# A macaron block on one core: the second expert stage finishes its rows and scatters them straight to the output

## The chip, the cores and the metric

The kernel runs on one core of a Trainium2 chip. Its engines are TensorE (PE, with its weight loads PEld), VectorE (DVE), ScalarE (ACT), GpSimd (POOL) and SyncE (SP), which issues DMAs. The metric is the time of one execution on the device in microseconds (us), as a median over runs; less is better.

## The reference

The input is x, 4 sequences of 1024 tokens with 256 features, all float32. Three layers follow each other, each with a residual:

```
x = x + 0.5 * ffn(layernorm(x))      # mixture of 8 experts, the best one for each token
x = x + attention(layernorm(x))      # 16 heads, causal
x = x + 0.5 * ffn(layernorm(x))      # the same mixture, the same weights

ffn:  logits = tokens @ Wr + br;  probs = softmax(logits);  e = argmax(probs)
      out = (relu(tokens @ W1[e] + b1[e]) @ W2[e] + b2[e]) * probs[e]
```

The expert's hidden width is 512. The change lies in the second mixture and in what follows it. For a token, the last layer's result is x + gate * y, where y is the expert's row with its second bias, and gate is 0.5 times the largest probability.

## The kernel before, in words

`stages` runs one block of instructions after another: `constants`, the first mixture, attention (`hand_over`, `project`, `attend`), the second mixture and `combine_out`. At the end of each block all engines wait for each other. A mixture is a call of `route` and one of `experts`, with a layer number 0 or 1. The residual x (128 partitions x 32 blocks x 256) stays in SBUF throughout.

`route` normalises the tokens, one sequence of eight 128-token blocks at a time: VectorE measures them (line 299), normalises them into the one buffer `xn` (line 317), SyncE stores `xn` to the DRAM tensor `xn_tok` (line 225), and TensorE turns it and computes the logits. The next sequence is normalised once the stores of the one before have landed (line 315). SyncE's queue also loads the expert weights, 2 MB for each two experts (line 220), into buffers from which GpSimd forms the remainders that float32r rounding leaves (line 448). In layer 1 the order on SyncE is: weights of experts 0 and 1, both stores of sequence 0, and then for each further sequence its two stores and the weights of two more experts.

Then VectorE picks each token's expert and its `gate` (line 368), and computes for each token a position in a list sorted by expert, where each expert's share is rounded up to blocks of 128. There are 39 such slot blocks. VectorE writes for each token marks of its slot block (`at_block`, lines 406 and 410; GpSimd makes the third, line 459) and of its row in it (`at_row`, four instructions, line 416). TensorE multiplies the two, 32 products into `slots_ps` (line 514), which says for each slot which token it holds. From this VectorE makes `slot_token` (the row to fetch) and `slot_out` (the row to write; a slot without a token gets a row of its own beyond the 4096 tokens).

`experts` runs over the 39 slot blocks. GpSimd fetches: it copies one column of `slot_token` (line 588, in `copy_token`), waits for its own copy and issues a gather of 128 rows from `xn_tok` (line 597). Four row buffers are used, four blocks ahead. TensorE turns the rows (line 744); ScalarE rounds them, VectorE forms the remainder (line 676, `rest_of_x`); TensorE multiplies with W1 (`up`), ScalarE copies, TensorE turns (line 761), VectorE adds the bias and clips (line 696), ScalarE rounds (line 644), VectorE forms the remainder in two halves (line 705), and TensorE multiplies with W2 (`down_high`, `down_rest`) into one of two PSUM tiles `y_ps`. VectorE adds the second bias into one of two buffers `y_rows` (line 685, `add_b2`), after the scatter from that buffer two blocks earlier has landed. GpSimd then copies a column of `slot_out` and scatters the 128 rows to the DRAM tensor `y_tok` (line 605, `send`). The order on GpSimd is written out: four gathers, then for each block j a gather of block j+4 and the scatter of block j, and at the end the scatters that are left. The gather of block j+4 waits for TensorE's turning of block j.

`combine_out` loads `y_tok` in four parts of 1 MB (line 1595, SyncE), computes x + gate * y in 32 instructions of VectorE (line 1604) and stores the result in four parts (line 1612, ScalarE's queue).

Of the kernel before, what the change touches and what calls it, by code (L numbers as in the profile page):

```python
# [15 lines left out]
P = 128  # L16
# [31 lines left out]
AHEAD = 16  # L48
# [62 lines left out]
def route(nc, k, layer):  # L111

    first = layer == 0
    with ExitStack() as ctx, nc.Block() as block:
# [43 lines left out]
        unused = sb("unused", [P, SLOT_BLOCKS])  # L158
        slot_f = sb("slot_f", [P, SLOT_BLOCKS])
# [11 lines left out]
        past = sb("past", [P, SLOT_BLOCKS, E])  # L171

# [4 lines left out]
        slots_ps = ps("slots_ps", [P, MARKS, SLOT_BLOCKS])  # L177
# [7 lines left out]
        xn_out = sem("xn_out")  # L185
        turned_made = sem("turned_made")
# [20 lines left out]
        @block.sync  # L207
        def _(sp):
            if first:
                sp.dma_start(b1_rows[:], k.b1_rows).then_inc(small_in, 16)  # L210
            def load_weights(b):

                for u in range(2):
                    for n in range(WEIGHT_PARTS):
                        slot = u * WEIGHT_PARTS + n
                        if not isinstance(b, int):

                            sp.wait_ge(rest_made, b * 2 * WEIGHT_PARTS + (slot + 1 - 2 * WEIGHT_PARTS))
                        src = weight_part(k.w1_dram, k.w2_dram, b * 2 + u, n)
                        sp.dma_start(raw[slot][:].rearrange("p (c n) -> p c n", c=src.shape[1]), src).then_inc(raw_in[u], 16)  # L220

            def store(b):
                for h in range(HALVES):
                    sp.wait_ge(xn_made, b * SEQ_BLOCKS + (h + 1) * HB)
                    sp.dma_start(k.xn_rows[bass.ds(b * SEQ_BLOCKS + h * HB, HB), :, :].rearrange("i p d -> p i d"),
                                 xn[:, h * HB:(h + 1) * HB, :]).then_inc(xn_out, 16)
# [9 lines left out]
            sp.wait_ge(xn_out, 16 * B * HALVES)  # L236

# [39 lines left out]
        def _(dve):  # L277
# [90 lines left out]
            ordered(nc.vector.tensor_scalar(k.gate[:], k.gate[:], 0.5, None, ALU.mult))  # L368

# [26 lines left out]
            for n in range(WEIGHT_PARTS):  # L396
                dve.wait_ge(raw_in[1], E // 2 * WEIGHT_PARTS * 16)
                if first:
# [13 lines left out]
                                    ALU.mult).then_inc(at_made, 1)  # L412
            dve.wait_ge(slot_block_made, 1)
# [22 lines left out]
            ordered(nc.vector.tensor_tensor(k.slot_out[:], unused[:], slot_f[:], ALU.add))  # L436

# [26 lines left out]
        def _(pe):  # L464
# [46 lines left out]
            for j in range(BLOCKS):  # L511
                if j % SEQ_BLOCKS == 0:
                    pe.wait_ge(at_made, j // SEQ_BLOCKS + 2)
                last = nc.tensor.matmul(slots_ps[:], at_row[:, j, :], at_block[:, j, :, :],
                                        start=(j == 0), stop=(j == BLOCKS - 1))
# [3 lines left out]
def mixture(nc, k, layer):  # L519
    with ExitStack() as ctx:  # L520
        k.w1_rest = ctx.enter_context(nc.sbuf_tensor(f"w1_rest_{layer}", [P, E * KD, HID], F32R))
        k.w2_rest = ctx.enter_context(nc.sbuf_tensor(f"w2_rest_{layer}", [P, E * KH, D], F32R))
        route(nc, k, layer)
        experts(nc, k, layer)


def experts(nc, k, layer):

    with ExitStack() as ctx, nc.Block() as block:
# [10 lines left out]
        x_rows = [sb(f"x_rows{u}", [P, D]) for u in range(AHEAD)]  # L540
# [7 lines left out]
        y_rows = [sb(f"y_rows{u}", [P, D]) for u in range(2)]  # L548
        b2 = sb("b2", [P, E, D])
        x_token = [sb(f"x_token{u}", [P, 1], I32) for u in range(AHEAD)]  # L550
        y_token = [sb(f"y_token{u}", [P, 1], I32) for u in range(2)]
# [7 lines left out]
        x_in = [sem(f"slot_x_in{u}") for u in range(AHEAD)]  # L559
# [13 lines left out]
        y_out = [sem(f"y_out{u}") for u in range(2)]  # L573
        PAIRS = SLOT_BLOCKS // 2
# [10 lines left out]
        def _(pool):  # L585
# [6 lines left out]
            def fetch(j, u, n, fresh=False):  # L592
                if not fresh:
                    pool.wait_ge(x_turned, j - (AHEAD - 1))
# [3 lines left out]
                    out=x_rows[u][:], out_offset=None, in_=k.xn_tok,  # L598
                    in_offset=bass.IndirectOffsetOnAxis(ap=x_token[u][:], axis=0)).then_inc(x_in[u], 16)

            def send(j, u, n):
# [3 lines left out]
                nc.gpsimd.indirect_dma_start(  # L605
                    out=k.y_tok, out_offset=bass.IndirectOffsetOnAxis(ap=y_token[u][:], axis=0),
                    in_=y_rows[u][:], in_offset=None).then_inc(y_out[u], 16)

            for j in range(AHEAD):
                fetch(j, j, j + 1, fresh=True)  # L610
            TURNS = (SLOT_BLOCKS - AHEAD) // AHEAD
            with pool.Fori(0, TURNS) as i:
                for u in range(AHEAD):
                    j = i * AHEAD + u
                    fetch(j + AHEAD, u, j * 2 + (AHEAD + 1))
                    send(j, u % 2, j * 2 + (AHEAD + 2))
            for j in range(TURNS * AHEAD, SLOT_BLOCKS):
                more = j + AHEAD < SLOT_BLOCKS
                if more:
                    fetch(j + AHEAD, j % AHEAD, j * 2 + (AHEAD + 1))  # L620
                send(j, j % 2, j * 2 + (AHEAD + 2) if more else SLOT_BLOCKS + j + 1)
            pool.wait_ge(y_out[0], 16 * (PAIRS + 1))
            pool.wait_ge(y_out[1], 16 * PAIRS)
# [44 lines left out]
        def _(dve):  # L668
# [9 lines left out]
            def add_b2(j, n, pair):  # L678
                e, u = dve.snap(expert[n], min_val=0, max_val=E - 1), n % 2
                if isinstance(j, int) and j < 2:  # L680
                    dve.wait_ge(b2_in, 16)
                else:
                    dve.wait_ge(y_out[u], 16 * pair)
                dve.wait_ge(y_made, j + 1)
                nc.vector.tensor_tensor(y_rows[u][:], y_ps[u][:],
                                        b2[:, bass.ds(e, 1), :].rearrange("p a d -> p (a d)"),
                                        ALU.add).then_inc(y_copied, 1)

            def activate(j, n, pair=0, more=True):

                e, u = dve.snap(expert[n], min_val=0, max_val=E - 1), n % 2
# [9 lines left out]
                if not (isinstance(j, int) and j == 0):  # L701
                    add_b2(j - 1, (n - 1) % AHEAD, pair)
# [10 lines left out]
            for j in range(3):  # L713
                activate(j, j % AHEAD)
            TURNS = (LAST - 4) // STEP
            with dve.Fori(0, TURNS) as i:
                for n in range(3, 3 + STEP):
                    activate(i * STEP + n, n % AHEAD, i * (STEP // 2) + (n - 1) // 2)
            for j in range(3 + TURNS * STEP, SLOT_BLOCKS):
                activate(j, j % AHEAD, (j - 1) // 2, more=j + 2 < SLOT_BLOCKS)  # L720
            add_b2(LAST, LAST % AHEAD, LAST // 2)

        @block.tensor
        def _(pe):
# [58 lines left out]
            def both(j, n, times):  # L783

                before, after = (n - 1) % AHEAD, (n + 1) % AHEAD
                up(j, n)
                find_expert(j + 1, after)
                turn_x(j + 1, after, times)
# [10 lines left out]
            for j in range(1, 3):  # L799
                both(j, j, (j + 1) // AHEAD + 1)  # L800
            TURNS = (LAST - 3) // STEP
            with pe.Fori(0, TURNS) as i:
                for n in range(3, 3 + STEP):
                    both(i * STEP + n, n % AHEAD, i * (STEP // AHEAD) + (1 + (n + 1) // AHEAD))
            for j in range(3 + TURNS * STEP, LAST):
                both(j, j % AHEAD, (j + 1) // AHEAD + 1)
# [777 lines left out]
def combine_out(nc, k):  # L1584

    with ExitStack() as ctx, nc.Block() as block:  # L1586
        y = [ctx.enter_context(nc.sbuf_tensor(f"y_back{s}", [P, SEQ_BLOCKS, D], F32)) for s in range(B)]
        y_in = [nc.alloc_semaphore(f"y_in{s}") for s in range(B)]
        added = nc.alloc_semaphore("y_added")
        out_done = nc.alloc_semaphore("out_done")  # L1590

        @block.sync
        def _(sp):
            for s in range(B):
                sp.dma_start(y[s][:], k.y_rows[s * SEQ_BLOCKS:(s + 1) * SEQ_BLOCKS, :, :]  # L1595
                             .rearrange("i p d -> p i d")).then_inc(y_in[s], 16)

        @block.vector
        def _(dve):
            for s in range(B):  # L1600
                dve.wait_ge(y_in[s], 16)
                for j in range(SEQ_BLOCKS):
                    row = k.x[:, s * SEQ_BLOCKS + j, :]
                    nc.vector.scalar_tensor_tensor(  # L1604
                        row, y[s][:, j, :], k.gate[:, s * SEQ_BLOCKS + j:s * SEQ_BLOCKS + j + 1], row,
                        ALU.mult, ALU.add).then_inc(added, 1)

        @block.scalar
        def _(act):
            for s in range(B):  # L1610
                act.wait_ge(added, SEQ_BLOCKS * (s + 1))
                act.dma_start(k.out_rows[s * SEQ_BLOCKS:(s + 1) * SEQ_BLOCKS, :, :].rearrange("i p d -> p i d"),
                              k.x[:, s * SEQ_BLOCKS:(s + 1) * SEQ_BLOCKS, :]).then_inc(out_done, 16)
            act.wait_ge(out_done, 16 * B)


def stages(nc, k):
# [7 lines left out]
    combine_out(nc, k)  # L1625


def common(nc, ctx, ins):
# [21 lines left out]
    k.slot_out = sb("slot_out", [P, SLOT_BLOCKS], I32)  # L1650
    k.block_index = sb("block_index", [P, BLOCKS], I32)
# [19 lines left out]
    k.out_rows = ins["out"].rearrange("b (i p) d -> (b i) p d", p=P)  # L1671
# [37 lines left out]
```

## Time and profile before

| what | us |
|---|---|
| median of 3 runs | 1240.12 (1236.19 to 1240.14) |
| the profiled execution's own time | 1239.26 |
| its span, first to last instruction | 1237.2 |
| second routing stage, about | 953 to 1030 |
| second expert stage, about | 1030 to 1211 |
| combining stage, about | 1211 to 1237 |

Over the span TensorE is busy 80%, VectorE 72%, ScalarE 45% and GpSimd 34%; the granted TensorE clock is 0.914 of full speed on average. These shares are averages over stages that have different limits, so the change is to be read from the last three stages. In the rows below, a time in brackets behind an instruction is the idle time of its engine before it, with what ended it.

### The profile page before, as it was taken

The page shows a single profiled execution, that of the slowest core. Times are in us where ns is not written, and L with a number is a line of the kernel's source. Part 1 is how long each engine was busy: PE and PEld are TensorE (multiplying, and loading weights), DVE is VectorE, ACT ScalarE, POOL GpSimd, SP SyncE. Part 2 cuts the span into 40 slices and gives each one's busy share as a digit, 9 for nine tenths or more (in the row PEclk, how much of TensorE's full clock was granted, in tenths as well). Part 3 has the DMA queues.
Part 4 walks back from the last instruction along what each step waited for, and adds up shares of the span by engine and source line. Part 5 has one row for each costly group of instructions (what it writes and reads, how often), then busy time and mean ns, then how long its engine had stood idle before and what let it go on. Part 6 is the DMA issues. An engine that isn't in the chain of part 4 may idle for free. (4 is left out here: it accounts for less than half of the span.)

```text
span 1237.2 us, 22919 instructions
## 1 busy us (share of the span) xinstructions
PE 995.4 (80%) x6549; PEld 596.4 (48%) x6550; DVE 886.1 (72%) x2171; ACT 553.2 (45%) x913; POOL 426.7 (34%) x682
## 2 busy tenths in 40 slices
PE   4519999927886699999999999999986526999960
PEld 2218787726764234444444444444423315777750
DVE  6775666637898588887888788888824885666644
ACT  3514444315543456654666456654663212444420
POOL 2744655533333122221222112212221653666640
PEclk9659999968998799999999999999998866999995
DMA  8712222232874944441454344440000732222118
GB/s 293 227 32 87 64 64 67 60 110 107 285 248 182 170 76 70 71 70 27 63 71 70 50 68 70 70 70 19 19 2 27 257 124 64 66 62 65 62 49 271
DMA packets 91202, 121.58 MB, mean 98 GB/s; under 512 B 11088, under 2 KB 61296, under 8 KB 90864
## 3 DMA queue, kind: packets, MB, share of 16 engines
q1 hardware_dynamic: 78640, 95.85, 32.7%
q0 software_dynamic: 7488, 20.46, 5.4%
q10 hardware_dynamic: 4992, 4.22, 1.0%
q8 instruction: 46, 0.75, 0.3%
q14 instruction: 36, 0.29, 0.1%
HBM read 76.32 MB, written 43.78 MB: 97 GB/s over the span
## 5 line engine op out<-in xcount | busy, mean ns | idle before, releaser
L853 DVE TENSOR_REDUCE top_scores<-side 128x1 f32<-128x128 f32 x720 | 359.6, 551 | 75.3 <-PE side L847 58.7
L1379 ACT ACTIVATE p_v<-s_ps 128x1024 f32<-128x1024 f32 (+3 forms) x384 | 300.5, 814 | 223.0 <-PE s_ps L1548 220.9
L1362 POOL TENSOR_SCALAR_AFFINE_SELECT p_v<-p_v 128x256 f32<-128x256 f32 x256 | 103.6, 408 | 439.0 <-ACT p_v L1379 438.7
L843 PE MATMUL side<-k,q 96*128 96x128 bf16 x720 | 217.1, 330 | 20.3 <-DVE top_scores L853 8.9
L1548 PE MATMUL s_ps<-q,k 99*128 99x512 bf16 (+3 forms) x768 | 188.7, 329 | 7.0 <-ACT p_v L1379 3.5
L1533 PE MATMUL sum_ps<-p_v,v 128*32 128x512 f32 (+3 forms) x1536 | 165.4, 502 | 1.6 <-POOL p_v L1362 1.5
L843 PEld LDWEIGHTS side<-k,q 96*128 96x128 bf16 x720 | 67.7, 96 | 190.7 <-DVE top_scores L853 145.0
L644 ACT CAST h_high<-h_cols 128x256 fp32r<-128x256 f32 x156 | 63.4, 407 | 155.4 <-DVE h_cols L696 144.8
L696 DVE TENSOR_SCALAR h_cols<-h_cols_ps,b_t 128x128 f32<-128x128 f32 x312 | 88.0, 344 | 61.8 <-PE h_cols_ps L761 61.7
L847 PE MATMUL side<-mask,ident_bf 128*128 128x128 bf16 x480 | 104.7, 221 | 0.0
L597 POOL DMA_INDIRECT x_rows<-xn_tok,x_token x78 | 78.3, 1003 | 63.9 <-POOL x_token L588 56.5
L605 POOL DMA_INDIRECT y_tok<-y_rows,y_token x78 | 77.6, 994 | 64.3 <-POOL y_token L588 63.5
L735 PE MATMUL y_ps<-w,h_high 128*128 x312 | 93.0, 329 | 2.1 <-ACT h_high L644 2.1
L448 POOL TENSOR_TENSOR w_rest<-raw,w 128x512 f32 (+1 forms) x56 | 71.5, 1314 | 62.7 <-DMA raw<-in_L_ffn_W_dram 34.1
L1548 PEld LDWEIGHTS s_ps<-q,k 99*128 99x128 bf16 x768 | 62.0, 99 | 42.8 <-ACT p_v L1379 14.4
L735 PE MATMUL y_ps<-w_rest,h_high 128*128 x312 | 82.2, 282 | 0.0
L676 DVE TENSOR_TENSOR x_rest<-x_cols_ps,x_high 128x256 fp32r<-128x256 f32 x78 | 33.1, 424 | 66.4 <-ACT x_high L631 66.1
L735 PE MATMUL h_ps<-w,x_high 128*128 x156 | 68.2, 437 | 3.3 <-DVE x_rest L676 2.0
L472 PE MATMUL turned<-ident,xn 128*128 128x128 f32 x128 | 29.1, 387 | 47.7 <-DVE xn L317 47.5
L977 POOL TENSOR_TENSOR p_parts<-p_rest,p_parts 128x512 bf16<-128x512 f32 x32 | 38.8, 1226 | 73.8 <-ACT p_parts L998 73.8
L735 PEld LDWEIGHTS y_ps<-w,h_high 128*128 128x128 f32 x312 | 58.3, 187 | 11.1 <-issue 2.7
L735 PE MATMUL h_ps<-w,x_rest 128*128 x156 | 62.5, 401 | 0.0
(190 smaller groups left out, 1675.1 us busy)
## 6 DMA issues: line engine op xcount, KB each, us to landing
raw<-in_L_ffn_W_dram SPq DMA_DIRECT2D x64, 256.0 KB, 3.7
q<-q_parts SPq DMA_DIRECT2D x96, 128.0 KB, 4.6
k<-k_parts SPq DMA_DIRECT2D x96, 128.0 KB, 7.4
xn_tok<-xn SPq DMA_DIRECT2D x16, 512.0 KB, 4.1
v_rows<-p_v SPq DMA_DIRECT2D x16, 512.0 KB, 7.5
v<-v_rows SPq DMA_DIRECT2D x16, 512.0 KB, 9.6
q_parts<-p_parts SPq DMA_DIRECT2D x8, 768.0 KB, 3.6
k_parts<-p_parts SPq DMA_DIRECT2D x8, 768.0 KB, 4.3
```

Of the source, the lines that this page charges most:

```text
L448: nc.gpsimd.tensor_tensor(weight_part(k.w1_rest, k.w2_rest, i * 2 + u, n), raw[slot][:].rearrange("p (c n) -> p c n", c=high.shape[1]), hi ...
L597: nc.gpsimd.indirect_dma_start(out=x_rows[u][:], out_offset=None, in_=k.xn_tok, in_offset=bass.IndirectOffsetOnAxis(ap=x_token[u][:], axis ...
L605: nc.gpsimd.indirect_dma_start(out=k.y_tok, out_offset=bass.IndirectOffsetOnAxis(ap=y_token[u][:], axis=0), in_=y_rows[u][:], in_offset=No ...
L696: last = nc.vector.tensor_scalar(h_cols[u][:, c, :], h_cols_ps[:, c, :], k.b1_t[:, bass.ds(e * KH + c, 1)], 0.0, ALU.add, ALU.max)
L735: last = nc.tensor.matmul(out, left, right.rearrange("p a n -> p (a n)"), start=start and n == 0, stop=stop and n == len(passes) - 1)
L843: last = nc.tensor.matmul(bank[:, 0:keys], q[0:LANES, hd, i * P:(i + 1) * P], kk[0:LANES, hd, h * HALF:h * HALF + keys], start=True, stop= ...
L847: last = nc.tensor.matmul(bank[:, keys - P:keys], k.ident_bf[:], k.mask[:], start=False, stop=True)
L853: return nc.vector.reduce_max(k.top[:, h, hd, i:i + 1], bank[:, 0:keys_sought(i, h)], AX_X)
L1362: nc.gpsimd.affine_select(out=probs[t % 2][:, p, :, 0:P], in_=probs[t % 2][:, p, :, 0:P], compare_op=ALU.is_ge, fill=0.0, base=0, pattern= ...
L1379: nc.scalar.activation(probs[t % 2][:, p, :, 0:n], s_ps[p][:, :, 0:n], ACT.Exp).then_inc(probs_made[p], 1)
L1533: last = nc.tensor.matmul(sum_ps[hd * V_PAD:(hd + 1) * V_PAD, HALF - n:HALF], v[g % 2][:, j, hd, :], probs[t % 2][:, hd // 2, hd % 2, 0:n] ...
L1548: last = nc.tensor.matmul(s_ps[p][:, a, 0:n], kk[g][:, p * 2 + a, j * P:(j + 1) * P], q[g][:, p * 2 + a, first:first + n], start=True, sto ...
```

## The change

In layer 1 the expert stage itself forms x + gate * y and scatters it to the output; `combine_out` is gone.

- `route`, layer 1: SyncE stores the residual x (4 MB) next to the normalised rows, in one DRAM tensor `both_tok` with rows of 2 KB; normalised rows now go to its first half. VectorE splits `gate` into three 16-bit parts and makes three more tables `at_gate`; TensorE has a second product beside each of the 32, so that each slot's gate comes out with its token; three small VectorE instructions make `slot_gate` of them.
- `experts`, layer 1: one gather brings a row's normalised and residual halves (2 KB). Eight row buffers are used (in the place of x, which is in DRAM by then), eight blocks ahead, and a gather waits for the finished rows of the block eight before. `add_b2` writes to `y_part`, and a new instruction `finish`, placed behind the two remainders of the next block, computes y_part * slot_gate + residual. The scatter goes to the output, with a bounds check that drops the slots without a token.
- `experts`, both layers: four buffers `y_rows` instead of two, so the wait for a scatter refers to the one four blocks earlier. In layer 1 this wait stands at `finish`, which writes the buffer.

```diff
 # route
             if not first:
                 load_weights(0)
+                sp.dma_start(k.both_rows[:, :, D:2 * D].rearrange("i p d -> p i d"), k.x[:]).then_inc(x_stored, 16)
             store(0)
...
+            if not first:
+                ordered(nc.vector.tensor_copy(gate_part[0][:], k.gate[:]))
+                ordered(nc.vector.tensor_tensor(gate_left[:], k.gate[:], gate_part[0][:], ALU.subtract))
+                ordered(nc.vector.tensor_copy(gate_part[1][:], gate_left[:]))
+                ordered(nc.vector.tensor_tensor(gate_part[2][:], gate_left[:], gate_part[1][:], ALU.subtract))
...
+            if not first:
+                dve.wait_ge(xn_out, 16 * B * HALVES)
+                for n in range(3):
+                    nc.vector.tensor_tensor(at_gate[:, :, n, :], at_block[:, :, 0, :],
+                                            gate_part[n][:].unsqueeze(2).broadcast_to([P, BLOCKS, SLOT_BLOCKS]),
+                                            ALU.mult)
...
+            if not first:
+                ordered(nc.vector.tensor_copy(k.slot_gate[:], slots_ps[:, 3, :]))
+                for n in (4, 5):
+                    ordered(nc.vector.tensor_tensor(k.slot_gate[:], k.slot_gate[:], slots_ps[:, n, :], ALU.add))
...
+                if not first:
+                    last = nc.tensor.matmul(slots_ps[:, MARKS:, :], at_row[:, j, :], at_gate[:, j, :, :],
+                                            start=False, stop=(j == BLOCKS - 1), skip_group_check=True)
 # experts
+        last_stage = layer == 1
+        RING = 2 * AHEAD if last_stage else AHEAD
+        if last_stage:
+            x_rows = [k.x[:, 2 * u:2 * u + 2, :].rearrange("p a d -> p (a d)") for u in range(RING)]
...
+        Y_RING = 4
...
             def fetch(j, u, n, fresh=False):
                 if not fresh:
-                    pool.wait_ge(x_turned, j - (AHEAD - 1))
+                    pool.wait_ge(y_copied if last_stage else x_turned, j - (RING - 1))
...
+                if last_stage:
+                    nc.gpsimd.indirect_dma_start(
+                        out=k.out_tok, out_offset=bass.IndirectOffsetOnAxis(ap=y_token[u][:], axis=0),
+                        in_=y_rows[u][:], in_offset=None, bounds_check=N_TOK - 1,
+                        oob_is_err=False).then_inc(y_out[u], 16)
...
+                if not isinstance(j, int) or j > 0:
+                    dve.wait_ge(y_copied, j)
+                nc.vector.tensor_tensor(y_part[:], y_ps[u][:], bias, ALU.add).then_inc(y_biased, 1)
+
+            def finish(j, n, times):
+                if not last_stage:
+                    return
+                if not isinstance(j, int) or j >= Y_RING:
+                    dve.wait_ge(y_out[n % Y_RING], 16 * times)
+                dve.wait_ge(y_biased, j + 1)
+                nc.vector.scalar_tensor_tensor(y_rows[n % Y_RING][:], y_part[:], k.slot_gate[:, bass.ds(j, 1)],
+                                               x_rows[n % RING][:, D:2 * D], ALU.mult, ALU.add).then_inc(y_copied, 1)
...
                 for half, units in halves:
                     dve.wait_ge(h_rounded, j * 2 + (half + 1))
                     nc.vector.tensor_tensor(h_rest[u][:, units, :], h_cols[u][:, units, :], h_high[u][:, units, :],
                                             ALU.subtract).then_inc(h_split, 1)
+                if not (isinstance(j, int) and j == 0):
+                    finish(j - 1, (n - 1) % STEP, times)
                 if more:
                     rest_of_x(j + 2, u)
...
-                    pe.wait_ge(y_copied, j - 1)
+                    pe.wait_ge(y_biased if last_stage else y_copied, j - 1)
 # stages
     mixture(nc, k, 1)
-    combine_out(nc, k)
```

## Rows read from the trace of the kernel before

**Rows 1.** The chain of waits, last steps (start, us, what)

```profile
1210.93 0.37 SPq L1595
...
1213.78 13.12 DMA y_back<-y_tok
```

**Rows 2.** Lines 529 and 1586 (ns min/median/max, first and last start)

```profile
L529 POOLq DRAIN  x2: 6432/6436/6440, 258.5 to 1204.3; - x2
...
L1586 POOLq EVENT_SEMAPHORE  x2: 17/17/17, 1237.0 to 1237.1; - x2
```

**Rows 3.** The timeline of GpSimd, second expert loop, one pair (start, us, what)

```profile
1089.86 0.20 POOL L588 COPY x_token<-slot_token 128x1 int32 x1
1090.87 1.00 POOL L597 DMA_INDIRECT x_rows<-xn_tok,x_token  x1 [0.81 <-POOL x_token L588]
1091.87 0.20 POOL L588 COPY y_token<-slot_out 128x1 int32 x1
1092.90 1.00 POOL L605 DMA_INDIRECT y_tok<-y_rows,y_token  x1 [0.83 <-POOL y_token L588]
```

**Rows 4.** The timeline of GpSimd, start of that loop

```profile
1029.98 0.18 POOL L588 COPY x_token<-slot_token 128x1 int32<-128x1 int32 x1 [7.13 <-POOLq L114]
...
1045.94 0.46 POOL L588 COPY y_token<-slot_out 128x1 int32 x1 [5.87 <-DVE y_rows L685]
...
1048.25 0.20 POOL L588 COPY x_token<-slot_token 128x1 int32 x1
```

**Rows 5.** The timeline of GpSimd, end of that loop

```profile
1184.08 0.31 POOL L588 COPY x_token<-slot_token 128x1 int32<-128x1 int32 x1
...
1201.66 0.98 POOL L605 DMA_INDIRECT y_tok<-y_rows,y_token  x1 [0.79 <-POOL y_token L588]
```

**Rows 6.** The timeline of all engines, transposes of gathered rows on TensorE

```profile
1041.76 0.38 PE L744 MATMUL x_cols_ps<-ident,x_rows 128*128 128x128 f32 x2
...
1045.26 0.38 PE L744 MATMUL x_cols_ps<-ident,x_rows 128*128 128x128 f32 x2
```

**Rows 7.** Who waited for whom, 1042 to 1205 us (total us, times, longest)

```profile
PEld x_cols_ps L744 <- DMA x_rows<-xn_tok,x_token: 17.4, 29, 2.2
POOL y_token L588 <- DVE y_rows L685: 12.3, 5, 5.9
```

**Rows 8.** Second routing stage: a stretch (last: granted clock, DMA share, GB/s), then timeline

```profile
959.00:964.00 5.00, 4.23 (x20) 3.10 (x21) 4.82 (x22) 2.35 (x4) 2.75 (x3) 0.70 1.07 386
...
961.25 9.98 POOL L448 TENSOR_TENSOR w_rest<-raw,w 128x512 f32 x8 [22.71 <-DMA raw<-in_L_ffn_W_dram]
...
966.43 6.24 DVE L317 TENSOR_SCALAR xn<-x,moments,scale 128x256 f32 x8 [1.78 <-DMA xn_tok<-xn]
...
977.99 2.67 DVE L317 TENSOR_SCALAR xn<-x,moments,scale 128x256 f32 x8 [0.27 <-DVE scale L311]
```

**Rows 9.** End of the second routing stage: timeline, one stretch, and line 416

```profile
1009.72 0.18 DVE L368 TENSOR_SCALAR gate<-gate 128x32 f32<-128x32 f32 x1
...
1019.26 1.46 DVE L410 TENSOR_TENSOR at_block<-at_block,block_index 128x1248 bf16<-128x1248 bf16 x1
...
1024.08 2.01 PE L514 MATMUL slots_ps<-at_block,at_row 128*128 128x117 bf16 x16 [14.14 <-DVE at_row L416]
...
1024.00:1026.00 2.00, 1.82 (x16) 1.45 (x16) 2.00 (x2) 0.00 (x0) 0.00 (x0) 0.50 0.00 0
...
L416 DVE TENSOR_TENSOR at_row<-row_index,slot_row x4: 1209/1210/3295, 1020.6 to 1026.1; 128x1024 bf16<-128x1024 int32 x4
```

**Rows 10.** VectorE beside GpSimd: timeline near 1093 and 1110, and line 1604

```profile
1093.32 0.75 DVE L705 TENSOR_TENSOR h_rest<-h_cols,h_high 128x256 fp32r<-128x256 f32 x2
...
1110.14 0.77 DVE L705 TENSOR_TENSOR h_rest<-h_cols,h_high 128x256 fp32r<-128x256 f32 x2
...
1110.11 0.48 POOL L588 COPY x_token<-slot_token 128x1 int32 x1
...
L1604 DVE SCALAR_TENSOR_TENSOR x<-y_back,gate,x x32: 475/476/484, 1217.2 to 1229.7; 128x256 f32<-128x256 f32 x32
```

More of the change, by code:

```diff
@@ L158, in route @@
         unused = sb("unused", [P, SLOT_BLOCKS])
+        gate_left = sb("gate_left", [P, BLOCKS])
+        gate_part = [sb(f"gate_part{n}", [P, BLOCKS], BF16) for n in range(3)]
         slot_f = sb("slot_f", [P, SLOT_BLOCKS])
@@ L513, in _ @@
                     pe.wait_ge(at_made, j // SEQ_BLOCKS + 2)
-                last = nc.tensor.matmul(slots_ps[:], at_row[:, j, :], at_block[:, j, :, :],
-                                        start=(j == 0), stop=(j == BLOCKS - 1))
+                last = nc.tensor.matmul(slots_ps[:, 0:MARKS, :], at_row[:, j, :], at_block[:, j, :, :],
+                                        start=(j == 0), stop=(j == BLOCKS - 1), skip_group_check=not first)
+                if not first:
+                    last = nc.tensor.matmul(slots_ps[:, MARKS:, :], at_row[:, j, :], at_gate[:, j, :, :],
+                                            start=False, stop=(j == BLOCKS - 1), skip_group_check=True)
             last.then_inc(slots_made, 1)
@@ L539, in experts @@
         AHEAD = 4
-        x_rows = [sb(f"x_rows{u}", [P, D]) for u in range(AHEAD)]
+        last_stage = layer == 1
+        RING = 2 * AHEAD if last_stage else AHEAD
+        if last_stage:
+            x_rows = [k.x[:, 2 * u:2 * u + 2, :].rearrange("p a d -> p (a d)") for u in range(RING)]
+        else:
+            x_rows = [sb(f"x_rows{u}", [P, D]) for u in range(RING)]
+        y_part = sb("y_part", [P, D])
         x_high = [sb(f"x_high{u}", [P, KD, P], F32R) for u in range(2)]
@@ L558, in experts @@
         b2_in = sem("b2_in")
-        x_in = [sem(f"slot_x_in{u}") for u in range(AHEAD)]
+        x_in = [sem(f"slot_x_in{u}") for u in range(RING)]
         token_copied = sem("token_copied")
@@ L572, in experts @@
         y_copied = sem("y_copied")
-        y_out = [sem(f"y_out{u}") for u in range(2)]
-        PAIRS = SLOT_BLOCKS // 2
+        y_biased = sem("y_biased")
+        y_out = [sem(f"y_out{u}") for u in range(Y_RING)]
         STEP = 2 * AHEAD
@@ L604, in send @@
                 copy_token(y_token[u], k.slot_out, j, n)
[L605 to L609, printed above, removed]
+                if last_stage:
[3 more added lines that the diff above has]
+                        oob_is_err=False).then_inc(y_out[u], 16)
+                else:
+                    nc.gpsimd.indirect_dma_start(
+                        out=k.y_tok, out_offset=bass.IndirectOffsetOnAxis(ap=y_token[u][:], axis=0),
+                        in_=y_rows[u][:], in_offset=None).then_inc(y_out[u], 16)
+            for j in range(RING):
                 fetch(j, j, j + 1, fresh=True)
-            TURNS = (SLOT_BLOCKS - AHEAD) // AHEAD
+            TURNS = (SLOT_BLOCKS - RING) // RING
             with pool.Fori(0, TURNS) as i:
[L613 to L618, printed above, removed]
+                for u in range(RING):
+                    j = i * RING + u
+                    fetch(j + RING, u, j * 2 + (RING + 1))
+                    send(j, u % Y_RING, j * 2 + (RING + 2))
+            for j in range(TURNS * RING, SLOT_BLOCKS):
+                more = j + RING < SLOT_BLOCKS
                 if more:
[L620 to L623, printed above, removed]
+                    fetch(j + RING, j % RING, j * 2 + (RING + 1))
+                send(j, j % Y_RING, j * 2 + (RING + 2) if more else SLOT_BLOCKS + j + 1)
+            for u in range(Y_RING):
+                pool.wait_ge(y_out[u], 16 * (1 + (LAST - u) // Y_RING))
         @block.scalar
@@ L676, in rest_of_x, with add_b2, activate @@
                 nc.vector.tensor_tensor(x_rest[u][:], x_cols_ps[:], x_high[u][:], ALU.subtract).then_inc(x_split, 1)
-            def add_b2(j, n, pair):
-                e, u = dve.snap(expert[n], min_val=0, max_val=E - 1), n % 2
-                if isinstance(j, int) and j < 2:
+            def add_b2(j, n, times):
+                e, u = dve.snap(expert[n % AHEAD], min_val=0, max_val=E - 1), n % 2
+                if isinstance(j, int) and j == 0:
                     dve.wait_ge(b2_in, 16)
-                else:
-                    dve.wait_ge(y_out[u], 16 * pair)
                 dve.wait_ge(y_made, j + 1)
[L685 to L691, printed above, removed]
+                bias = b2[:, bass.ds(e, 1), :].rearrange("p a d -> p (a d)")
+                if not last_stage:
+                    if not isinstance(j, int) or j >= Y_RING:
+                        dve.wait_ge(y_out[n % Y_RING], 16 * times)
+                    nc.vector.tensor_tensor(y_rows[n % Y_RING][:], y_ps[u][:], bias, ALU.add).then_inc(y_copied, 1)
+                    return
[3 more added lines that the diff above has]
+            def finish(j, n, times):
+                if not last_stage:
+                    return
+                if not isinstance(j, int) or j >= Y_RING:
+                    dve.wait_ge(y_out[n % Y_RING], 16 * times)
+                dve.wait_ge(y_biased, j + 1)
+                nc.vector.scalar_tensor_tensor(y_rows[n % Y_RING][:], y_part[:], k.slot_gate[:, bass.ds(j, 1)],
+                                               x_rows[n % RING][:, D:2 * D], ALU.mult, ALU.add).then_inc(y_copied, 1)
+            def activate(j, n, times=0, more=True):
+                e, u = dve.snap(expert[n % AHEAD], min_val=0, max_val=E - 1), n % 2
                 dve.wait_ge(h_turned, j + 1)
@@ L701, in activate @@
                 if not (isinstance(j, int) and j == 0):
-                    add_b2(j - 1, (n - 1) % AHEAD, pair)
+                    add_b2(j - 1, (n - 1) % STEP, times)
                 for half, units in halves:
@@ L712, in _ @@
                 rest_of_x(j, j)
-            for j in range(3):
-                activate(j, j % AHEAD)
-            TURNS = (LAST - 4) // STEP
+            FIRST = Y_RING + 1
+            for j in range(FIRST):
+                activate(j, j % STEP)
+            TURNS = (LAST - 1 - FIRST) // STEP
             with dve.Fori(0, TURNS) as i:
[L717 to L721, printed above, removed]
+                for n in range(FIRST, FIRST + STEP):
+                    activate(i * STEP + n, n % STEP, i * (STEP // Y_RING) + (n - 1) // Y_RING)
+            for j in range(FIRST + TURNS * STEP, SLOT_BLOCKS):
+                activate(j, j % STEP, (j - 1) // Y_RING, more=j + 2 < SLOT_BLOCKS)
+            add_b2(LAST, LAST % STEP, LAST // Y_RING)
+            finish(LAST, LAST % STEP, LAST // Y_RING)
         @block.tensor
@@ L799, in _ @@
             for j in range(1, 3):
-                both(j, j, (j + 1) // AHEAD + 1)
+                both(j, j, (j + 1) // RING + 1)
             TURNS = (LAST - 3) // STEP
@@ L1581, in _ @@
                     side_product("project", j - 1, 0, 0, 0, count, where)
[L1584 to L1614, printed above, removed]
 def stages(nc, k):
```

30 lines of the change are left out of this document (19 added, 11 removed).

## Prediction

> **What bounds the kernel now.** The chain of waits is read first. Its last steps are the combining stage alone: the first load of written rows is issued at 1210.93 us, and a 13.12 us wait for such a load is its longest piece [rows 1]. So everything behind 1210.93 is serial. The view by line shows what stands before it: after its last scatter GpSimd spends 6.44 us in a DRAIN at the end of the second expert stage (it begins at 1204.3), and only then do the other engines go on; the program ends with the combining stage's semaphores at 1237.1 [rows 2].
>
> The expert stage is read next, from GpSimd's timeline. A steady pair is copy of the token column 0.20, a gap of 0.81, gather 1.00, copy 0.20, a gap of 0.83, scatter 1.00: 4.04 us, with GpSimd waiting for nobody but itself [rows 3]. From the copy at 1048.25 to the one at 1184.08 there are 33 pairs, so 4.116 us each [rows 4, 5]. TensorE can do better: two transposes of gathered rows start 3.50 us apart while rows are in stock [rows 6], and over the stage it waits 17.4 us for gathers [rows 7]. So GpSimd is the bound, except at both ends: of its 12.3 us of waiting for finished rows [rows 7], 5.87 come before the first scatter [rows 4] and the other 6.4 in the four others, before the last scatters.
>
> The routing stage before it runs on VectorE, which is delayed by the SyncE queue: the second sequence's normalisation begins at 966.43 because the first one's stored rows still had to land [rows 8].
>
> **The change, part by part.** The sum is made on the profiled execution: span 1237.2, time 1239.26, so 2.06 outside the span; the median of the three runs, 1240.12, is 0.9 above it.
>
> *Combining stage gone.* From 1210.93 to 1237.2: 26.3 us less. The drain does not go: it belongs to the end of the expert stage, and the new program ends with it. From the last scatter's end (1201.66 + 0.98 = 1202.64) to 1210.93 stay 8.3 us [rows 1, 2, 5]. Bounds: 18 us (if an end as long as this gap were added a second time) to 33 us (if the drain were cut as well).
>
> *Loads and stores of routing.* SyncE now puts 4.19 MB of residual rows behind the first 2 MB of weights and ahead of the first store of normalised rows, in one queue. The engines moved 386 GB/s in this stretch [rows 8], so the first store lands 11 us later and the second normalisation begins at 977.3 instead of 966.43. By then GpSimd's first eight weight remainders (961.25 to 971.23) are over; beside them this normalisation took 6.24, without them one takes 2.67 [rows 8]. It ends at 980.0 instead of 972.67: 7.3 us later. Stores, weight loads, GpSimd's remainders and the third and fourth sequences all follow on it in the old order, so I carry 7.5 on. Bounds: 4 (if other waits absorb it) to 14 (if 300 GB/s is all that 1 KB rows into 2 KB strides get).
>
> *Gate columns in routing.* Four small VectorE steps, like the 0.18 us one on the gate, and three at the end, with their waits: 7 x 0.21 = 1.5 us, all on VectorE's chain. Three products of 128x1248 stand between the marks and the four row tables; the like of them took 1.46 [rows 9]: 4.4 us (2.2 if 16-bit operands went twice as fast). Then TensorE has 64 products instead of 32. Sixteen took 2.01, at the lower clock, 1.2 GHz (the granted share is 0.50 there); before, groups of eight arrived at the pace of the tables (1.21 each), so it ended some 4.4 us after its start at 1024.08. Now 64 x 0.126 = 8.1 us after it: 3.7 later. Together 1.5 + 4.4 + 3.7 = 9.6; bounds 5 (TensorE at full clock, fast products) to 12. Routing: 7.5 + 9.6 = +17.1.
>
> *Expert loop.* Same 78 copies and DMAs on GpSimd, but eight gathers come first. They take 16.1 us where five took 10 and then waited 5.87. The first finished row comes later than before, since the finishing instruction stands behind the two remainders (0.75) and takes 0.48 itself [rows 10], and the 1 MB of second bias now shares the engines with 2 KB gathers (I take 0.8): ready 18.2 us after the first copy, so GpSimd still idles 2. Then 31 pairs at 4.12: 127.7. With four row buffers VectorE may run four scatters ahead, so at the end of pair 30 row block 34 is being finished; four blocks are left, at TensorE's 3.5 and with the shorter last one some 14.5, then the last copy and scatter, 2.3: 16.8 (eight scatters alone would need 16.2). Sum 18.2 + 127.7 + 16.8 = 162.7, against 1202.64 - 1029.98 = 172.7 [rows 4, 5]: 10.0 less. What hides the finishing instruction: VectorE, which waits for TensorE in each block; without that cover it would cost 39 x 0.48 = 18.6. Its wait for the scatter of four blocks ago will be long once VectorE has caught up, from about block 17; behind it stands the remainder of x for the block after next, hence TensorE, but GpSimd, the bound, is then four pairs behind and waits for neither.
>
> *Unknown prices.* No row shows a gather of 2 KB rows or a scatter with a bounds check. Nearest rows: both DMAs take 1.00 on GpSimd whichever way they go [rows 3]. From below I take nothing off (the number of indices is the same); from above, twice the bytes could cost 1.00 more per gather, and the check the time of a copy, 0.20, per scatter. I take 0 for both, as the row nearest to either is this same instruction with the same 128 indices. Dropped rows (the slots without a token) cost no less on GpSimd.
>
> *Layer 0.* Four row buffers instead of two: VectorE's waits there are for TensorE and not for scatters, as in the second stage [rows 7], so 0.
>
> *Sum.* 1237.2 - 26.3 + 17.1 - 10.0 = 1218.0; with 2.06 outside, 1220.1, and 0.9 for the median against the profiled run: 1221.
>
> A rule speaks against the new finishing instruction. The row: a copy on GpSimd that began with a 0.77 us pair of VectorE remainders took 0.48 instead of 0.20, while a gather or scatter beside such a pair (the one at 1092.90, beside 1093.32) stayed at 1.00 [rows 3, 10]. The Trainium skill, "SBUF — State Buffer", section "Who interferes with whom", says that a VectorE instruction with two SBUF inputs and a GpSimd instruction that reads SBUF exclude each other, the later one blocking fully. By that rule the copies suffer, as the trace agrees (0.28 more), and the DMAs need not; if each block's finish met a copy, the time would be that of the second rival below.
>
> **The rivals.**
> *A. The gather's price goes with its bytes.* In the second loop alone, GpSimd would take 2.00 instead of 1.00 for a gather: 39 us more in a loop which it bounds, 1260. For it: GpSimd's span of 1.00 is its own work, not the landing, and no row has another size. Against: it is the same for both directions, which suggests work by index. It decides from 0.49 us more per gather (19 / 39): above that the kernel is slower than before.
> *B. VectorE and GpSimd meet in each block.* Finish is released by a scatter's landing, so it may fall into step with GpSimd's copies: 0.48 x 39 = 18.6 more, 1239.6, no change; half of it, or a check at 0.20 per scatter (7.8), gives about 1230. For it: the stretched copy. Against: over 33 pairs the excess over 4.04 is only 0.08 on average, though remainders stand in every block.
> *C. Routing pays less.* The stores land beside idle time and TensorE rises to 2.4 GHz in its 64 products: +9 instead of +17, and the loop bounded by 4.04: 1210.
> *D. The end does not go.* The drain or the program's end grows by what the combining stage hid, 8 us: 1229. The drain's equal 6.43 and 6.44 in both layers speaks against.
>
> **How the numbers follow.** Forecast 0.58 (1221, itself between 1213 and 1229); A 0.13; B 0.12; C 0.12; D 0.05. A measurement of this kernel tells 0.3% (3.7 us) from no change. Faster: the forecast, C, D and nearly half of B, 0.80; same: the rest of B, 0.06; slower: A and a worse B, 0.14. The range runs from 1206 (C with a quicker loop) to 1240 (B in full); A and an extreme C are left out.
>
> **What would show it.** Right: the first gather copy near 1047; eight gathers without a pause; pairs of 4.04 to 4.2; the last scatter near 1210 and the end 8.3 us behind it. Gather or scatter above 1.1 us shows A or the check; copies mostly above 0.3 show B; the second normalisation before 972 or after 982, or its row tables' products ending other than 8 us later, show the routing term wrong. A long wait of GpSimd for finished rows within the loop would mean that VectorE or TensorE became the bound, which none of my steps has.

## The result, and the profile after

The changed kernel takes 1221.24 us (median of 4 runs, 1219.39 to 1226.26) against 1238.63 for the kernel before, measured beside it: a ratio of 0.9868, 95% interval 0.9832 to 0.9904. Measured once more, beside three experiments, it took 1222.06 (0.9869, 0.9850 to 0.9887). The profiled execution of the changed kernel has a span of 1218.7 us, 18.5 less than before.

Its stages by the profile, in us. Routing runs from the issue of the first weight load to GpSimd's first token copy, the loop from there to the end of the last scatter, the end from there to the span's end:

| | start of routing | routing | loop | end |
|---|---|---|---|---|
| before | 953.28 | 76.70 | 172.66 | 34.56 |
| after | 954.70 | 90.51 | 165.34 | 8.15 |
| difference | +1.4 | +13.8 | -7.3 | -26.4 |

The end first. These are lines of the new expert stage (the old stage's line 529 is 557 now), seen line by line, with ns min/median/max and the first and last start:

```profile
L557 POOLq EVENT_SEMAPHORE  x4: 17/17/17, 266.1 to 1218.6; - x4
...
L557 POOLq DRAIN  x2: 6435/6438/6441, 259.6 to 1212.0; - x2
```

The DRAIN is as long as before [rows 2] and now stands at the end of the program: the last scatter ends at 1210.55, and 8.15 us later the span is over.

GpSimd's timeline in the changed kernel (start, us, what; in brackets the idle time ahead and what ended it):

```profile
1045.21 0.19 POOL L623 COPY x_token<-slot_token 128x1 int32<-128x1 int32 x1 [13.59 <-POOLq L114]
...
1060.31 0.98 POOL L632 DMA_INDIRECT x<-both_tok,x_token  x1 [0.81 <-POOL x_token L623]
1062.37 0.18 POOL L623 COPY x_token<-slot_token 128x1 int32 x1 [1.08 <-DVE y_rows L741]
...
1092.05 0.20 POOL L623 COPY x_token<-slot_token 128x1 int32 x1
1093.07 1.00 POOL L632 DMA_INDIRECT x<-both_tok,x_token  x1 [0.81 <-POOL x_token L623]
1094.07 0.20 POOL L623 COPY y_token<-slot_out 128x1 int32 x1
1095.19 1.00 POOL L641 DMA_INDIRECT out_dram<-y_rows,y_token  x1 [0.92 <-POOL y_token L623]
...
1189.30 0.20 POOL L623 COPY x_token<-slot_token 128x1 int32<-128x1 int32 x1
...
1209.56 0.99 POOL L641 DMA_INDIRECT out_dram<-y_rows,y_token  x1 [0.88 <-POOL y_token L623]
```

The 5.87 us of idling before the first scatter [rows 4] have become 1.08. A gather of 2 KB rows takes 1.00, as one of 1 KB rows did [rows 3]. The gap ahead of a scatter has grown from 0.83 to 0.92. From 1062.37 to 1189.30 there are 30 pairs of a gather and a scatter, so 4.23 each. The tail, which begins after the 31st pair at 1193.44, is eight scatters one behind the other, although VectorE starts on the last row at 1206.72 already:

```profile
1206.72 0.48 DVE L741 SCALAR_TENSOR_TENSOR y_rows<-y_part,slot_gate,x 128x256 f32<-128x256 f32 x1
...
1208.49 0.19 POOL L623 COPY y_token<-slot_out 128x1 int32<-128x1 int32 x1
```

VectorE's timeline in the second routing stage of the changed kernel:

```profile
978.81 2.68 DVE L326 TENSOR_SCALAR xn<-x,moments,scale 128x256 f32 x8 [12.74 <-DMA both_tok<-xn]
...
994.84 10.15 DVE L326 TENSOR_SCALAR xn<-x,moments,scale 128x256 f32<-128x256 f32 x8 [0.77 <-DMA both_tok<-xn]
...
1011.74 0.42 DVE L366 TENSOR_TENSOR weight<-logits_upto,top 128x256 f32<-128x256 f32 x1
...
1015.93 1.19 DVE L379 CAST gate_part<-gate 128x32 bf16<-128x32 f32 x1
1017.15 1.20 DVE L380 TENSOR_TENSOR gate_left<-gate,gate_part 128x32 f32<-128x32 f32 x1
...
1029.41 6.27 DVE L430 TENSOR_TENSOR xn<-at_block,gate_part 128x1248 bf16<-128x1248 bf16 x3
1035.60 4.62 DVE L436 TENSOR_TENSOR at_row<-row_index,slot_row 128x1024 bf16<-128x1024 int32 x4
```

Counted from the start of routing, the second normalisation begins 24.1 us in, where it was 13.15 before [rows 8]: it waits 12.74 for the first store to land. As GpSimd is idle by then, it takes 2.68 and not 6.24.

### The profile page after: what moved, and what is told of

Its sections match the earlier page's. It is cut to its first block and busy times, and to the rows that moved or that the text cites. A ratio compares the mean times of both kernels' runs of the same rounds, so it can differ in the third digit from the quotient of the medians.

```text
span 1218.7 us, 23046 instructions
## 1 busy us (share of the span) xinstructions
PE 984.1 (81%) x6581; PEld 595.1 (49%) x6582; DVE 887.0 (73%) x2188; ACT 552.0 (45%) x913; POOL 427.5 (35%) x682
## 5 line engine op out<-in xcount | busy, mean ns | idle before, releaser
L794 PE MATMUL y_ps<-w,h_high 128*128 x312 | 89.0, 317 | 2.1 <-ACT h_high L685 2.1
L794 PE MATMUL h_ps<-w_rest,x_high 128*128 x156 | 62.6, 401 | 0.0
L1592 PEld LDWEIGHTS sum_ps<-p_v,v 128*32 128x32 f32 x1536 | 30.5, 108 | 59.3 <-issue 51.3
```

What stands on the lines that cost most here:

```text
L794: last = nc.tensor.matmul(out, left, right.rearrange("p a n -> p (a n)"), start=start and n == 0, stop=stop and n == len(passes) - 1)
L1592: last = nc.tensor.matmul(sum_ps[hd * V_PAD:(hd + 1) * V_PAD, HALF - n:HALF], v[g % 2][:, j, hd, :], probs[t % 2][:, hd // 2, hd % 2, 0:n] ...
```

## Experiments

The residual store late, one wait for both token copies, and both together were timed in five rounds beside the changed kernel; the other eight variants ran once each and are read by their stages (us):

| run | routing | loop | end | time |
|---|---|---|---|---|
| changed kernel again | 90.7 | 166.3 | 8.1 | 1222.06 |
| store late | 81.5 | 165.7 | 8.1 | 1214.01 |
| one wait | 92.0 | 151.7 | 8.1 | 1209.44 |
| both | 83.8 | 152.5 | 8.2 | 1201.54 |
| no check | 89.5 | 162.2 | 8.4 | 1216.27 |
| four ahead | 91.4 | 197.4 | 8.2 | 1254.10 |
| two rows | 92.0 | 173.5 | 8.0 | 1230.24 |
| no finish | 91.4 | 167.3 | 8.1 | 1223.05 |
| no gate columns | 83.9 | 165.8 | 8.1 | 1213.16 |
| other queue | 86.4 | 167.3 | 8.1 | 1217.90 |
| wait early | 90.6 | 171.4 | 8.2 | 1226.81 |
| kernel before again | 77.2 | 172.1 | 34.4 | 1240.03 |

In the eight profiles of the changed kernel and of variants with the same routing, routing takes 89.5 to 92.0; in the five with the same loop, the loop takes 165.3 to 167.3, nearly all of the difference from GpSimd's first wait (1.1 to 2.8), while the pair stays within 4.23 to 4.24. Smaller differences say nothing. The first wait goes with the landing of the second bias: VectorE waited 0.2 us for it where GpSimd's first wait was 1.08, and 1.8 where it was 2.84.

> The changed kernel unaltered, as the base for the three others: 1221, its profile with routing at 90.5 us, the second expert loop at 165.3 us, the tail at 8.2 us. Either theory expects the same.

The loop is 1 us longer than expected, from the first wait (2.05 instead of 1.08; VectorE waited 1.1 us for the second bias).

**Store late.**

```diff
             if not first:
                 load_weights(0)
-                sp.dma_start(k.both_rows[:, :, D:2 * D]..., k.x[:]).then_inc(x_stored, 16)
             store(0)
...
                 store(b)
                 load_weights(b)
+            if not first:
+                sp.dma_start(k.both_rows[:, :, D:2 * D]..., k.x[:]).then_inc(x_stored, 16)
```

> The 4 MB of residual rows are stored behind all other stores and loads of the routing stage instead of ahead of them. Theory: in the changed kernel the store costs only because the first store of normalised rows queues behind it; the engines' queues are idle for some 30 us at the end of routing, so there it is free: the second normalisation begins some 11 us earlier, routing falls from 90.5 by about 7.4 us, time 1213.8. Rival: 4 MB take their 11 us wherever they stand, or VectorE's steps after the experts are chosen run beside GpSimd's last remainders again and give 3 us back: 1217 to 1221.

Time 1214.01, ratio to the kernel before 0.9806 (0.9788 to 0.9824). Here VectorE's second normalisation is where it was before:

```profile
966.42 6.32 DVE L327 TENSOR_SCALAR xn<-x,moments,scale 128x256 f32 x8 [0.96 <-DMA both_tok<-xn]
```

It begins 12.3 us into routing instead of 24.1. Routing falls by 9.2, a little more than the 7.4: TensorE's 64 products also end earlier after their start (below). Issued at 1001.87, the 4 MB land 15.3 us later, some 18 us before the stage ends. So they cost nothing at the end of the queue, within routing's spread of 2.5.

**Other queue.** The same store issued from ScalarE's queue at the early time.

> The 4 MB of residual rows are issued on ScalarE's queue at the same early time instead of SyncE's. Theory (the order within one queue is what delays the first store): the two queues share the engines, the first store lands some 7 us earlier than in the changed kernel, but the first weights later; routing 84 to 87. Rival (the bytes ahead of the store are what counts): routing stays near 90.

Routing 86.4, the second normalisation at 19.8 us in: 4.3 earlier than behind the store in one queue, 7.5 later than with the late store. So the order in the queue is the smaller part of the delay; the rest comes with 4 MB in flight at the early time, whichever queue has them. Neither theory nor rival alone gives this.

**No gate columns.** Parts, tables, second products and the last three steps are left out.

> The gate columns are left out of routing: no parts of the gate, no three tables, no second product beside each of the 32, and a gate of 1 for each slot, so the output lacks the true gate. Theory: what they cost is 4.1 for the tables, 1.7 for the products, 0.7 for the last three steps, and nothing or up to 3 for the parts: routing 84, loop unchanged at 165 to 166. Rival: VectorE's and TensorE's extra work is hidden behind the weight remainders: routing stays at 90.

Routing 83.9, as expected: the gate columns cost 6.6 to 6.8 (give or take the spread of 2.5), not the 9.6 of the forecast.

**One wait.** Both copies, one wait for them, then the gather and the scatter as before.

```diff
+            def fetch_and_send(j, ux, uy, n):
+                pool.wait_ge(y_copied, j + 1)
...
+                nc.gpsimd.tensor_copy(x_token[ux][:], k.slot_token[:, bass.ds(j + RING, 1)]).then_inc(token_copied, 1)
+                copy_token(y_token[uy], k.slot_out, j, n)
...
```

> In the second expert loop GpSimd copies both token columns, waits once, and then issues gather and scatter. Theory: the loop is bounded by GpSimd's own pair of 4.2 us; one gap of 0.8 less gives 3.4, so TensorE's 3.5 becomes the bound: 31 pairs at 3.55 instead of 4.23, 21 us less there, of which a longer tail takes back some 8 (less stock of finished blocks): 1208. Rival: the wait for the scatter's landing at the write paces the loop (VectorE waits 24 us for it), and then the pair stays near 4.2: 1221.

Time 1209.44, ratio 0.9754 (0.9738 to 0.9771). GpSimd's timeline there:

```profile
1123.18 0.22 POOL L653 COPY x_token<-slot_token 128x1 int32 x1
1123.31 0.20 POOL L623 COPY y_token<-slot_out 128x1 int32 x1
1124.34 1.00 POOL L655 DMA_INDIRECT x<-both_tok,x_token  x1 [0.82 <-POOL y_token L623]
1125.64 1.01 POOL L658 DMA_INDIRECT out_dram<-y_rows,y_token  x1 [0.30 <-issue]
1126.63 0.23 POOL L653 COPY x_token<-slot_token 128x1 int32 x1
```

A pair takes 3.45 here, 3.52 on average. VectorE no longer waits for any scatter in this run. So GpSimd was the bound, and VectorE's wait for scatters only followed it. During the pairs GpSimd now waits once for a finished row and TensorE for no gather; TensorE turns rows 3.48 to 3.49 apart in most blocks, so the two go at nearly the same pace. The tail takes back a part, as expected: from the last gather's copy to the end of the last scatter 28.4 instead of 21.3.

**Both.**

> Both edits together, on different stages. Theory: they add up, 1200. Rival: what one of them frees is taken back by the other, 1208 or more.

Time 1201.54, ratio 0.9698 (0.9684 to 0.9713). The two gains add up: 8.1 and 12.6 alone, 20.5 together. This version beats both kernels.

**No check.** The scatter goes to the old DRAM tensor without `bounds_check`.

> The scatters of the second loop go, without a bounds check, to the DRAM tensor that the kernel before used, so the output is not written. Theory: the check's price is the gap of 0.92 instead of 0.83 ahead of each scatter, 0.09 x 39 = 3.5 us: gap 0.83 again, pair 4.14, loop 161.8. Rival: the slower pair (4.23 where 4.12 was expected) comes from the finishing instruction beside GpSimd's copies, and the gap stays: loop 165.3.

The gap ahead of each scatter is back at 0.83, the pair is 4.15 and the loop 162.2:

```profile
1097.62 0.99 POOL L641 DMA_INDIRECT y_tok<-y_rows,y_token  x1 [0.83 <-POOL y_token L623]
1098.61 0.20 POOL L623 COPY x_token<-slot_token 128x1 int32 x1
1099.63 1.00 POOL L632 DMA_INDIRECT x<-both_tok,x_token  x1 [0.82 <-POOL x_token L623]
```

The price stands before the DMA and not in it. In the changed kernel GpSimd's queue has 39 MOVE instructions on the scatter's line that neither the kernel before nor this run has. The run changes the scatter's target together with the check; that the check is the cause and not the target is argued from these MOVEs, and from the gather's gap, which stayed at 0.81 though its DRAM tensor changed as well.

**Four ahead** (`RING = AHEAD`) and **two rows** (`Y_RING = 2`).

> Four row buffers for gathered rows in the second loop instead of eight. Theory: GpSimd idles again before the first pair (8 us of gathers, then nothing until 17), so 35 pairs follow instead of 31, and the tail is shorter: loop at least 174, up to 188 if a gather four blocks ahead now lands too late for each block. Rival: the depth of the gathers does not matter, the four buffers for finished rows gave the gain: 165.

Worse than the theory's worst: a pair takes 4.80. Who waited for whom there, 1066 to 1227 us (total us, times, longest):

```profile
PEld x_cols_ps L803 <- DMA x<-both_tok,x_token: 39.7, 33, 2.6
...
POOL x_token L623 <- DVE y_rows L741: 20.6, 22, 1.6
```

The gather waits for the finished row, the row for TensorE, and TensorE for the gather: a ring of latencies. The kernel before could do with four buffers; by the code its gather waited only for the turning, though no run moves this wait alone. With four buffers the change would have been slower than the kernel before, so eight buffers are a need of it as much as its gain.

> Two buffers for finished rows instead of four, in both layers. Theory: VectorE may be only two scatters ahead, so after the last pair six blocks are left instead of four; at 3.5 each the tail grows by 6 to 7: loop 172; pairs stay at 4.2. Rival: two buffers suffice, as in the kernel before where VectorE never waited for a scatter: 165.

Pairs stay at 4.22, and from the last gather's copy to the end of the last scatter it takes 27.4 instead of 21.3. As in the theory, the two extra buffers pay in the tail. The other 2 us of the loop are the first wait (3.50), as the second bias landed late here (VectorE waited 2.7 for it).

**No finish** and **wait early.**

> The finishing instruction is left out, and the second bias is added straight into the row buffers (gate and residual are missing from the output). Theory: it is hidden but for two small things, the first finished row (1.2 us earlier, which shortens GpSimd's first wait by 1.1) and some stretched copies (0.09 per pair, of which half goes): loop 163. Rival: finish meets GpSimd's copies in each block, 0.48 x 39: loop 150 to 155.

Both theory and rival missed: the loop got no shorter, and the pair grew to 4.31. With the instruction gone, its wait for the scatter had moved up to the second bias. The last run moves the wait alone:

```diff
                 if not isinstance(j, int) or j > 0:
                     dve.wait_ge(y_copied, j)
+                if not isinstance(j, int) or j >= Y_RING:
+                    dve.wait_ge(y_out[n % Y_RING], 16 * times)
                 nc.vector.tensor_tensor(y_part[:], y_ps[u][:], bias, ALU.add).then_inc(y_biased, 1)
```

> The wait for the scatter of four blocks earlier stands one step ahead, at the second bias, before the two remainders; the finishing instruction stays where it is. Theory, from the run without that instruction: a wait there releases the remainders in step with GpSimd's copies, more copies are stretched (27 above 0.25 us instead of 15), pair 4.30 instead of 4.23, loop 167 to 168. Rival: the place of the wait does not matter, only its length: loop 165.3 to 166.3 as in both profiles of the changed kernel.

The loop is 171.4 and the pair 4.35, beyond what the theory gave, in its direction; 28 copies take more than 0.25. VectorE's and then GpSimd's timeline of this run:

```profile
1153.67 0.42 DVE L734 TENSOR_TENSOR y_part<-y_ps,b 128x256 f32<-128x256 f32 x1 [1.53 <-DMA out_dram<-y_rows,y_token]
1154.01 0.75 DVE L762 TENSOR_TENSOR h_rest<-h_cols,h_high 128x256 fp32r<-128x256 f32 x2
```

```profile
1154.02 0.44 POOL L623 COPY y_token<-slot_out 128x1 int32 x1
1155.39 1.00 POOL L641 DMA_INDIRECT out_dram<-y_rows,y_token  x1 [0.92 <-DVE y_rows L743]
```

The landed scatter releases bias and remainders just when GpSimd's next copy is due, and this repeats in pair after pair: the copies add up to 0.58 in a pair, where the changed kernel has 0.47. So the place of the wait matters: at the write it lets the remainders run ahead, which is worth 0.12 in each pair and 3.6 in the 31 pairs. Of the rest of the loop's difference most is the first wait (3.34), which this edit does not touch. Between the last two runs, whose waits stand in the same place, the finishing instruction costs 0.03 in a pair (4.35 against 4.31): it is hidden.

**The kernel before, again.**

> The kernel before, unaltered, for a second profile of it: start of the second routing stage at 953.3 as in the first, or later, as in the profiles since (954.1 to 957.2). If it begins there too, the 1.4 us by which the changed kernel came late to that stage is spread between executions; if not, the change costs something ahead of it.

Its routing starts at 954.37, and in the twelve profiles of the changed kernel and its variants it starts at 953.7 to 957.2. The 1.4 us ahead of routing lie within that spread.

## Why the prediction was right or wrong

The time came out as forecast, but by luck: two steps missed in opposite directions, routing by 3.3 and the loop by 2.7, and nearly cancelled. By the prediction's own signs the products' end showed the routing term wrong, and pairs of 4.23 lie just above its 4.2.

*The combining stage*: -26.3 forecast, -26.4 measured; the drain stays, as said, and the end of 8.15 (forecast 8.3) rules rival D out.

*Loads and stores*: right in place and size. Counted from the start of routing, the second normalisation begins 11.0 us later (forecast 10.9), and the fourth 7.5 later (forecast 7.5). Before, the fourth was

```profile
985.95 9.82 DVE L317 TENSOR_SCALAR xn<-x,moments,scale 128x256 f32<-128x256 f32 x8 [0.68 <-DMA xn_tok<-xn]
```

The late store shows that the store's early place was the cause; the other queue shows that the order in one queue, by which the forecast reckoned, is not all of it.

*Gate columns*: 9.6 forecast, 6.3 measured (13.8 - 7.5); this step was mis-sized. The largest miss is TensorE's 64 products: 8.1 forecast, 5.96 measured, so some 1.7 us more than before and not 3.7. The working divided 2.01 us by 16, but that busy time held a gap and the 0.30 us of the last product. In the changed kernel the stretches of these products are (columns as in [rows 8]: PE's busy time and count stand first, the last three are granted clock, DMA share and GB/s):

```profile
1036.90:1040.00 3.10, 3.04 (x32) 3.07 (x33) 3.10 (x3) 0.00 (x0) 0.00 (x0) 0.50 0.00 0
1040.00:1042.10 2.10, 2.10 (x24) 2.10 (x23) 1.28 (x4) 0.00 (x0) 0.00 (x0) 0.50 0.03 8
1042.10:1043.00 0.90, 0.82 (x14) 0.66 (x11) 0.00 (x0) 0.00 (x0) 0.00 (x0) 0.92 0.00 0
```

Some 0.1 us each at 1.2 GHz, and the last ones twice as fast at 2.4; so of rival C's rise of the clock only the end happened. The three tables were sized rightly: 4.1 net (the 6.27 hold 2.1 by which the first of them was stretched beside GpSimd's mark table, which the row tables bore before). The parts of the gate cost 2.9 instead of 0.84, for two of them ran beside GpSimd's last remainders; but the steps before them did not any more. In the kernel before, the first of three such steps took

```profile
1002.87 1.35 DVE L357 TENSOR_TENSOR weight<-logits_upto,top 128x256 f32<-128x256 f32 x1
```

and now 0.42; over the three, 2.9 came back. This exchange was not forecast.

*Expert loop*: -10.0 forecast, -7.3 measured. First wait: 17.2 us into the loop instead of 18.2. The tail: 17.1 after the last pair (forecast 16.8). But the forecast had the last finished rows set the tail, and GpSimd's eight scatters set it: the last row is finished 13.8 after the last pair, and its scatter has to wait in line. The two limits lie 1 us apart, so the number hides this. The 31 pairs: 131.1 instead of 127.7, and this is the step that failed: the bounds check was taken at 0, and the run without it has pairs shorter by 0.08 (0.09 in the gap) and a loop shorter by 3.1. It lies inside the bound of 0.20 that the forecast gave. Against the kernel before, the gaps of a pair are 0.09 longer, and its gathers and scatters 0.03, as a few of them take longer than 1.00 (below). Gathers of 2 KB cost nothing more on GpSimd, so rival A is out by the timeline.

*Rival B* did not happen: of eleven copies that ran beside the finishing instruction alone none took more than 0.28; 15 of the 78 copies took more than 0.25 us, where 16 did before, and without the finishing instruction it was no fewer (27). The Trainium skill's rule in "SBUF — State Buffer", section "Who interferes with whom", by which a VectorE instruction with two SBUF inputs contends with a GpSimd instruction that reads SBUF, agrees with these traces: copies beside the remainders take up to 0.47, while most gathers and scatters beside them stay at 1.00. Which block's copies meet them depends on what released VectorE, as the early wait shows.

*VectorE's wait at the write* was forecast from about block 17; it begins with block 16 and adds up to 23.9 us in 18 times while the pairs run, without delaying GpSimd:

```profile
DVE y_rows L741 <- DMA out_dram<-y_rows,y_token: 23.9, 18, 1.6
```

*Open*: why five of the 78 gathers and scatters (four of them scatters) take 1.11 to 1.23 us, and why unchanged routing varies by 2.5. The two profiles of the kernel before have none and two above 1.05, the run with two row buffers none and the one with one wait 17, so the 2 KB rows alone do not explain them.

## What to carry to other kernels

Before a stage is folded into the one ahead of it, look whether what it needs (here a second copy of x) is put in a queue in front of something that is waited for; the same bytes at the end of the queue were free, and on another queue at the same early time they were not. In a loop bounded by an issuing engine, look at its waits for itself: one wait for two small copies was worth 12.6 us here. Deeper buffers come first, though: with half of them the same loop lost 32 us (gathers) or 6 in its tail (finished rows). Where two engines delay each other, as GpSimd's copies and VectorE's remainders do here, the place of a wait decides who meets whom, so look at where waits stand and not only at the work.

## What the runs showed of the hardware that was not expected

A scatter with a bounds check costs GpSimd 0.09 us more than one without it to another tensor, ahead of the DMA and not in it. The granted clock rose at different points of the same 64 products: in the changed kernel it stood at 0.50 for their first 5.2 us, in the run with the late store for some 2.5, after which 41 of them ran in a stretch at 0.95:

```profile
1028.00:1031.00 3.00, 2.47 (x26) 2.50 (x27) 3.00 (x4) 0.00 (x0) 0.00 (x0) 0.50 0.00 0
1031.00:1033.50 2.50, 2.30 (x41) 2.13 (x38) 1.94 (x5) 0.00 (x0) 0.00 (x0) 0.95 0.00 0
```
